# Four staging buffers instead of two, and values computed with keys on partitions, in an attention and ternary feed-forward layer on eight cores

## The edit

Three things change in the attention stage. Staged tiles go through four buffers: the two others lie in space of the attention output, later in the part of the global keys that is not yet filled. A next load is issued when the buffer's own last user is done, and the places of `stat`, `norm` and `abs` in the blocks are shifted. The value groups are computed with keys on partitions: the token tile of 128 is the stationary side and 128 weight columns move, so 16 products of 512 columns become 64 of 128 columns; ScalarE copies the result straight to its place, and the value transposes by DMA are gone. Some loads of the output projection's weights (`wo`) are issued later, and the loads of the pairs' weights no longer wait for transposed tokens from pair 3 on. The order of projection groups moves one key group of pair 1 ahead.

```diff
-        slots = {0: (), 1: (6, 7, 8), 13: (1, 2, 3, 5, 6, 8, 9, 11, 12),
-                 14: (1, 3, 5, 7, 9)}.get(p, (2, 3, 5))
...
-            at += [(c + 6, "stat", t), (c + 7, "stat", t + 1), (c + 9, "norm", t),
-                   (c + 10, "norm", t + 1), (c + 12, "stat", t + 2), (c + 13, "norm", t + 2),
-                   (c + 14, "stat", t + 3), (c + 15, "norm", t + 3)]
...
+                at += [(2, "stat", t), (3, "stat", t + 1), (5, "stat", t + 2),
+                       (7, "stat", t + 3), (9, "norm", t), (10, "norm", t + 1),
+                       (11, "norm", t + 2), (12, "norm", t + 3)]
+        slots = {0: (), 1: (5, 6, 7, 15, 17, 18), 13: (4, 6, 7, 8, 10, 11, 12),
+                 14: (1, 3, 5, 7)}.get(p, (12, 14, 16))
+        for k, i in enumerate(slots):
+            at.append((i, "abs", na))
+            room[na] = k % (2 if p > 12 else 3)
...
+            PLACE[u] = u[1] % 4 if u[0] == "stat" else ROOM[u[1]]
...
-    for b, tiles in ((end13 + 2, (8, 9, 10, 12)), (DONEAT["vg", 13, 0] + 1, (0, 1, 2, 3, 13, 14)),
-                     (DONEAT["v", 14, 2] + 1, (4, 5, 6, 7)),
+    for b, tiles in ((DONEAT["v", 13, 2] + 1, (8, 12)),
+                     (DONEAT["vg", 13, 0] + 1, (0, 1, 2, 3)),
+                     (DONEAT["v", 14, 2] + 1, (9, 10, 13, 14, 4, 5, 6, 7)),
...
-                i = t.matmul(pF[g.index % 2], w[:, dc * 128:(dc + 1) * 128], x,
-                             start=(dc == 0), stop=(dc == NDC - 1))
+                wd = w[:, dc * 128:(dc + 1) * 128]
+                if kind[0] == "v":
+                    for k in range(4):
+                        i = t.matmul(pF[g.index % 2][:, k * 128:(k + 1) * 128],
+                                     x[:, k * 128:(k + 1) * 128], wd,
+                                     start=(dc == 0 and k == 0),
+                                     stop=(dc == NDC - 1 and k == 3))
+                else:
+                    i = t.matmul(pF[g.index % 2], wd, x,
+                                 start=(dc == 0), stop=(dc == NDC - 1))
...
-                if VSEQ[g] >= 2:
-                    a.wait_ge(*turned(VALUES[VSEQ[g] - 2]))
-                a.activation(VT(g), pF[g.index % 2], AF.Copy).then_inc(*a_val.up(g))
+                if len(g.kind) == 2:
+                    dst = AB[:, 24576 + kt0(g) * 128:24576 + kt0(g) * 128 + 512]
...
+                a.activation(dst, pF[g.index % 2], AF.Copy).then_inc(*a_val.up(g))
...
-                y.dma_start(stage[q % 2], src).then_inc(*l_s[q % 2].up(q, 16))
-            def turn_values(h):
...
+                y.dma_start(stage(u), halves(src)).then_inc(*l_s[PLACE[u]].up(u, 16))
...
-                        sload(PLACE["stat", x] + 2)
+                        sload(NEXT.get(("stat", x)))
                     elif kind == "abs":
                         y.wait_ge(*v_abs.at(x))
-                        sload(PLACE["abs", x] + 2)
+                        sload(NEXT.get(("abs", x)))
```

More of the change, by code:

```diff
@@ L76, in plan @@
         names += [("q", p, 0), ("k", p, 0), ("v", p, 0)]
+        names += [("k", p, 1)]
         if p == 1:
             names += [("kg", 0, 0), ("vg", 0, 0)]
-        names += [("k", p, 1), ("v", p, 1), ("q", p, 1), ("k", p, 2), ("v", p, 2)]
+        names += [("v", p, 1), ("q", p, 1), ("k", p, 2), ("v", p, 2)]
         if p < NBLK:
@@ L100, in plan @@
         done.setdefault(b, []).append(g)
-    back, na = {}, 0
+    back, room, na = {}, {}, 0
     for p in range(NPAIR):
@@ L109, in plan @@
                    (2, "lnorm", 10), (3, "lnorm", 11)]
-            at += [(4, "stat", 0), (4, "stat", 1), (6, "norm", 0), (6, "norm", 1),
-                   (8, "stat", 2), (8, "stat", 3), (9, "norm", 2), (10, "norm", 3)]
-        slots = {0: (), 1: (6, 7, 8), 13: (1, 2, 3, 5, 6, 8, 9, 11, 12),
-                 14: (1, 3, 5, 7, 9)}.get(p, (2, 3, 5))
[L114 to L119, removed]
+            at += [(4, "stat", 0), (5, "stat", 1), (6, "stat", 2), (7, "stat", 3),
+                   (7, "norm", 0), (8, "norm", 1), (9, "norm", 2), (10, "norm", 3),
+                   (10, "stat", 4), (11, "stat", 5), (12, "stat", 6), (13, "stat", 7),
+                   (13, "norm", 4), (14, "norm", 5), (15, "norm", 6), (16, "norm", 7)]
         elif p < 13:
             t = 4 * p + 4
-            c = 2 if p == 1 else 0
-            at += [(c + 6, "stat", t), (c + 7, "stat", t + 1), (c + 9, "norm", t),
-                   (c + 10, "norm", t + 1), (c + 12, "stat", t + 2), (c + 13, "norm", t + 2),
-                   (c + 14, "stat", t + 3), (c + 15, "norm", t + 3)]
+            if p == 1:
+                at += [(8, "stat", t), (9, "stat", t + 1), (10, "stat", t + 2),
+                       (11, "stat", t + 3), (11, "norm", t), (12, "norm", t + 1),
+                       (13, "norm", t + 2), (14, "norm", t + 3)]
+            else:
[7 more added lines that the diff above has]
+            room[na] = k % (2 if p > 12 else 3)
+            na += 1
         at.sort(key=lambda u: u[0])
@@ L129, in plan @@
     assert na == NABS
-    return steps, runs, base, before, rest, share, done, back
-STEPS, RUNS, BASE, BEFORE, REST, SHARE, DONE, BACK = plan()
+    return steps, runs, base, before, rest, share, done, back, room
+STEPS, RUNS, BASE, BEFORE, REST, SHARE, DONE, BACK, ROOM = plan()
 NBLOCK = len(STEPS) // 2
 NITER = NBLOCK + 4
-STAGED = [u for n in range(NITER) for u in BACK.get(n, [])
-          if u[0] in ("stat", "abs")]
-PLACE = {u: i for i, u in enumerate(STAGED)}
+PLACE = {}
+NEXT = {}
+for n in range(NITER):
+    for u in BACK.get(n, []):
+        if u[0] in ("stat", "abs"):
+            PLACE[u] = u[1] % 4 if u[0] == "stat" else ROOM[u[1]]
+            for w in [w for w in PLACE if w != u and w not in NEXT and PLACE[w] == PLACE[u]]:
+                NEXT[w] = u
 GROUPS = BEFORE + REST
 DONEAT = {g[:3]: b for b, gs in DONE.items() for g in gs}
+ABSAT = {x: b for b, us in BACK.items() for kind, x in us if kind == "abs"}
 NORMAT = {x: b for b, us in BACK.items() for kind, x in us if kind == "norm"}
-VALUES = [g for g in GROUPS if g.kind[0] == "v"]
-VSEQ = {g: i for i, g in enumerate(VALUES)}
 FIND = {g[:3]: g for g in GROUPS}
@@ L157, in late @@
             b = DONEAT[kind, p - 1, part] + 1
-            if 2 <= p < 14:
-                b = max(b, NORMAT[4 * p - 1] + 1)
+            if p == 2:
+                b = max(b, NORMAT[7] + 1)
             at.setdefault(b, []).append((kind, p))
@@ L162, in late @@
         at.setdefault(DONEAT["kg", p, 0] + 2, []).append(("table", p + 1))
-    end13 = [e for p, qc, e in RUNS[:-4] if p == 15][-1]
-    for b, tiles in ((end13 + 2, (8, 9, 10, 12)), (DONEAT["vg", 13, 0] + 1, (0, 1, 2, 3, 13, 14)),
-                     (DONEAT["v", 14, 2] + 1, (4, 5, 6, 7)),
+    for b, tiles in ((DONEAT["v", 13, 2] + 1, (8, 12)),
+                     (DONEAT["vg", 13, 0] + 1, (0, 1, 2, 3)),
+                     (DONEAT["v", 14, 2] + 1, (9, 10, 13, 14, 4, 5, 6, 7)),
                      (RUNS[LASTG[1]][2] + 2, (11, 15))):
@@ L261, in build_nc @@
         VG = lambda kt: AB[:, 24576 + kt * 128:24576 + (kt + 1) * 128]
-        VGB = lambda kt: AB[:, 24576 + kt * 128:24576 + kt * 128 + 512].rearrange(
-            "p (k c) -> p k c", k=4)
         GAO = lambda qc: AB32[:, 16384 + qc * 1024:16384 + qc * 1024 + 512]
@@ L274, in build_nc @@
         KL = lambda p, c0, c1: MID[:, 2048 + p % 2 * 1536 + c0:2048 + p % 2 * 1536 + c1]
-        VT = lambda g: MID[:, 5120 + VSEQ[g] % 2 * 512:5632 + VSEQ[g] % 2 * 512]
         VL = lambda p, kt: MID[:, 7168 + p % 2 * 1536 + kt * 128:7296 + p % 2 * 1536 + kt * 128]
-        VLB = lambda p, third: MID[:, 7168 + p % 2 * 1536 + third * 512:
-                                   7680 + p % 2 * 1536 + third * 512].rearrange(
-                                       "p (k c) -> p k c", k=4)
         EX = lambda n: MID[:, 10240 + n % 4 * 1024:11264 + n % 4 * 1024]
         EX3 = lambda n: EX(n).rearrange("p (h q) -> p h q", h=2)
+        XLT3 = lambda x: XLT[x % 2].rearrange("p (h c) -> p h c", h=2)
         XLT = [MID[:, 14336:16384], XL2[:]]
@@ L291, in build_nc, with stage @@
         TRI3 = TRI[:].rearrange("p (h q) -> p h q", h=2)
-        stage = [XS[:, 0:2048], AUX32[:, 0:2048]]
-        pstage = stage + [AB32[:, 3072:5120], AB32[:, 5120:7168]]
+        halves = lambda x: x.rearrange("p (h c) -> p h c", h=2)
+        pairs2, pairs3 = AB32[:, 3072:5120], AB32[:, 5120:7168]
+        keys = halves(AB32[:, 8192:16384])
+        pstage = [halves(XS[:, 0:2048]), halves(AUX32[:, 0:2048]), halves(pairs2),
+                  halves(pairs3)]
+        def stage(u):
+            k = PLACE[u]
+            if u[0] == "stat":
+                p = u[1] // 4 - 1
+            else:
+                p = [p for p in range(NPAIR) if ABSAT[u[1]] >= BASE[p] + 4][-1]
+            if k == 2 and p >= 6:
+                return keys[:, :, 0:1024]
+            if k == 3 and p >= 10:
+                return keys[:, :, 1024:2048]
+            return pstage[k]
```

(89 more changed lines are left out.)

## The computation

```python
def attn(x):                       # x [1, 8192, 2048], 32 heads of 64
    q, k, v = (heads(x @ W.T) for W in (Wq, Wk, Wv))
    q, k = apply_rope(q, k, pos, pos)
    # heads 0..29: blocks of 1024 queries, keys from 512 before the block, causal
    out_local = sliding_window_attention_blockwise(q[:, :30], k[:, :30], v[:, :30], 1024)
    # heads 30, 31: all 8192 keys, causal
    out_global = global_attention(q[:, 30:], k[:, 30:], v[:, 30:])
    return concat(out_local, out_global) @ Wo.T + bo

def bitlinear(x, w):               # ternary weights, gamma over the whole matrix
    gamma = mean(abs(w))
    return x @ clip(round(w / (gamma + 1e-8)), -1, 1).T

def ffn(x):
    return bitlinear(sigmoid(bitlinear(x, w1)) * bitlinear(x, w2), w3)

x = x + layernorm(attn(layernorm(x)))
x = x + layernorm(ffn(layernorm(x)))
```

## Where the time went without the edit

| stretch, us | stage | PE busy | DVE busy | ACT busy | PE clock | DMA share | GB/s |
|---|---|---|---|---|---|---|---|
| 0 to 110 | own tokens, first pair | 65.33 | 73.04 | 37.09 | 0.95 | 0.83 | 206 |
| 110 to 330 | attention | 189.09 | 136.26 | 101.75 | 0.95 | 0.79 | 191 |
| 330 to 600 | attention | 233.20 | 163.86 | 136.57 | 0.94 | 0.75 | 178 |
| 600 to 900 | attention | 272.83 | 187.01 | 158.18 | 0.96 | 0.81 | 187 |
| 900 to 1000 | attention | 82.84 | 53.69 | 46.33 | 0.91 | 0.85 | 193 |
| 1000 to 1150 | last pairs, output projection | 118.08 | 62.55 | 55.29 | 0.89 | 0.63 | 165 |
| 1150 to 2143 | output projection, feed-forward | 969.95 | 611.81 | 97.80 | 0.99 | 0.74 | 251 |

### Its profile

How to read it: one execution, slowest core, us unless ns; L and a number is a source line. 1 busy time by engine, 2 the same in 40 slices (tenths; PEclk the granted TensorE clock), 3 DMA queues, 4 the chain that set the end, 5 groups by cost and what they waited for, 6 DMA issues and landing times.

```text
span 2143.2 us, 29025 instructions; the slowest of 8 cores (2124.2 to 2143.2 us)
## 1 busy us (share of the span) xinstructions
PE 1931.3 (90%) x9816; PEld 820.2 (38%) x10006; DVE 1288.2 (60%) x1688; ACT 633.0 (30%) x884; POOL 152.9 (7%) x224
## 2 busy tenths in 40 slices
PE   3887998888989898977789999999999999999998
PEld 2332333333333333322234444444444444444443
DVE  6656665666656666555426566664688886345546
ACT  3333555454555454553523411111100000000000
POOL 0101111111111111111100000000000000000000
PEclk9998999999999999998989999999999999999999
DMA  9768876778767878879735598999599995547726
GB/s 260 159 150 212 194 199 164 183 181 182 193 174 184 193 182 181 208 171 216 183 107 196 188 315 306 330 315 332 197 307 318 324 326 197 177 136 238 255 85 211
DMA packets 242463, 462.29 MB, mean 216 GB/s; under 512 B 166032, under 2 KB 166288, under 8 KB 202256
## 3 DMA queue, kind: packets, MB, share of 16 engines
q1 hardware_dynamic: 231760, 423.19, 64.9%
q0 software_dynamic: 10560, 37.23, 10.4%
HBM read 437.69 MB, written 16.78 MB: 212 GB/s over the span
## 4 chain that ended last, share of the span: by engine, by line
PE 55%; DMA 17%; DVE 15%; SPq 4%; issue 4%; ACT 3%; another core or an unknown queue 1%; DVEq 0%; ACTq 0%; POOL 0%; POOLq 0%
PE pSA L634 7%; PE pSB L634 7%; PE pG L499 5%; DMA XS<-w_t 5%; PE pT L499 5%; DMA AUX<-w_t 4%; DMA AUX<-x_glob 4%; PE pDN L634 4%; PE pAV L634 4%; PE pT L634 4%; PE pG L634 4%; SPq L1217 3%; DMA XS<-x_glob 3%; DVE BNL L676 3%; DVE AS L717 3%
## 5 line engine op out<-in xcount | busy, mean ns | idle before, releaser
L1025 ACT ACTIVATE MID<-pSA,BIA 128x1024 bf16<-128x1024 f32 x212 | 222.0, 1047 | 397.6 <-PE pSA L519 335.1
L499 PE MATMUL pG<-XA,WQS 128*128 128x512 bf16 x969 | 254.4, 402 | 71.3 <-DVE MID L708 58.8
L499 PE MATMUL pT<-XA,WQS 128*128 128x512 bf16 x910 | 230.9, 394 | 45.8 <-DVE MID L708 43.3
L1025 ACT ACTIVATE MID<-pSB,BIA 128x1024 bf16<-128x1024 f32 (+1 forms) x212 | 207.3, 978 | 0.0
L717 DVE TENSOR_REDUCE AS<-XA 128x1 f32<-128x2048 f32 x82 | 186.2, 2278 | 0.0
L499 PEld LDWEIGHTS pG<-XA,WQS 128*128 128x128 bf16 x1008 | 94.6, 102 | 214.0 <-issue 128.0
L634 PE MATMUL pSA<-MID,WQS 128*128 128x512 bf16 x721 | 164.7, 384 | 4.1 <-DVE XA L815 3.3
L499 PEld LDWEIGHTS pT<-XA,WQS 128*128 128x128 bf16 x944 | 88.9, 100 | 178.5 <-issue 90.3
L541 PE MATMUL pDN<-MID,ONB 128*64 128x512 bf16 (+3 forms) x848 | 153.5, 364 | 0.0
L634 PE MATMUL pSB<-MID,WQS 128*128 128x512 bf16 x659 | 147.8, 379 | 0.7
L537 PE MATMUL pAV<-MID 128*64 128x512 bf16 (+1 forms) x600 | 111.3, 371 | 13.6 <-DVE AB L730 10.6
(11 more groups left out here) (237 smaller groups left out, 2728.4 us busy)
## 6 DMA issues: line engine op xcount, KB each, us to landing
XA<-w_t SPq DMA_DIRECT2D x145, 1024.0 KB, 11.1
XS<-w_t SPq DMA_DIRECT2D x72, 1024.0 KB, 7.9
AUX<-w_t SPq DMA_DIRECT2D x47, 1024.0 KB, 6.6
XS<-x_glob SPq DMA_DIRECT2D x28, 1024.0 KB, 7.3
AUX<-x_glob SPq DMA_DIRECT2D x28, 1024.0 KB, 6.7
WQS<-wk_t POOLq DMA_DIRECT2D x16, 512.0 KB, 12.8
XA<-x_glob SPq DMA_DIRECT2D x8, 1024.0 KB, 5.4
r<-XA SPq DMA_DIRECT2D x8, 1024.0 KB, 3.9
```

Source lines behind the costliest of these rows:

```text
L499: i = t.matmul(pF[g.index % 2], w[:, dc * 128:(dc + 1) * 128], x, start=(dc == 0), stop=(dc == NDC - 1))
L1025: a.activation(EX3(n)[:, :, s.o:512], pS3[n % 2][:, :, s.o:512], AF.Exp, bias=(bg_c if s.p == 15 else bl_c)(s.qc, s.kt), scale=0.125).then ...
```

## Measured

Faster: a run takes 3.4% less time than it did.

The changed kernel takes 2070.84 us, the median of its runs, against 2139.35 us before: a ratio of 0.9662, 95% interval 0.9628 to 0.9695, which is 72 us of 2140. (Now and then an execution of either kernel, with the cores of one die at a lower clock, takes longer; ratios leave those out.) The profiled execution took 2070.84 us; its slowest core is core 0 again, with a span of 2069.3 us, 73.9 us less than before.

A forecast was written before the change was run, and what follows sets the result against it. TensorE was taken to set the pace from 110 to 1000 us, busy 778 of 890 us. The terms -77 - 25 + 10 + 12 sum to -80 us, so about 2060 us, 80% range 2015 to 2110.

The forecast's parts named there:

- 80% of the waits on the rotary embedding go, 77 us: 110 to 1000 us: four buffers and new places remove 80% of TensorE's 96.5 us of rotary embedding waits, 77 us gained.
- The higher clock brings 25 us: TensorE, 110 to 1000 us: each long wait lowers the clock, about 1.7 us lost; 24 waits make 41 us, 25 counted.
- The short products add 10 us: 61 value groups: 64 short products take 3.6 us against 3.4 us for 16 long ones; 10 us added.
- The forecast's way to a slower kernel: Value groups: weight load not hidden behind 128 columns, about 6 us instead of 3.4 us; about 2190 us; slower 0.09.
- The turns by DMA matter only as load on the DMA, and that and the late output projection tiles cost 12 us: DMA, 0.75 to 0.85 busy: value transposes leave it, shorter stage asks more, eight output projection tiles load late; 12 us added.

## Review

### Why the prediction held, and what its sum left out

The prediction was right in direction and size: about 2060 us, between 2015 and 2110, and 2070.84 us was measured. The main cause of the gain is the one it named: VectorE stands less in front of staged tiles that haven't landed, 115.3 us in place of 198.1 between 110 and 1000 us, and so TensorE's waits for VectorE to empty a projection bank fell there from 96.5 to 28.6 us; from 70 us to the output projection TensorE's idle time fell by 67.6 us, which is the whole of the 67.1 us by which that stretch got shorter. Below, the old and the new order are the places of VectorE's statistics, normalisations and sums in the blocks before and after the change, and a turn is the DMA transpose of a value group.

That the total came out so near was luck. The prediction gave the buffers and the new order together 102 us (77 and 25) and charged 22 us for the new way to make values and the later weight loads (10 and 12). Measured, four buffers and the new order with the values still turned took 2139.2 us, a ratio to the kernel before of 0.9981: a gain of some 4 us, within the noise. Making the values without turns brought the other 68 us. So one term was about 98 us too good and the other about 90 us too bad. Neither part makes the measured gain by itself: short products without turns, alone on the kernel before, gave 26 us. Where the order lets them work, the buffers are worth much more: with the old order of VectorE's work and the values still turned (and the change's small shifts of weight loads and of one projection group) they took the kernel to 2027.7 us, 5.4% below the kernel before in the same comparison. Point by point:

- *80% of the waits on the rotary embedding go, 77 us.* In the trace 68 us went, 70%. The mechanism is right, the size nearly so. But of the reason given, that four buffers and the new order give each load three blocks or more, the second half was wrong. The new order of the work costs: with the old order, four buffers and short products the kernel took 2008.3 us, 62 us less than the change, and TensorE's waits on the rotary embedding were 8.3 us in all. The prediction counted blocks between one use of a buffer and the next, and didn't ask when the queue would come to issue the load. The new order puts a pair's four normalisations in successive blocks; each is followed by a transpose in the sync engine's queue, and in a bunch all but the first hold that queue for about 6 us. A buffer that was free at 550.0 us got its next load issued at 557.6 us, and the statistics waited 5.9 us for it; such waits on this buffer came to 68.0 us. Moving the last two normalisations two and three blocks later gave 2034.5 us. That places some 38 of the 62 us in the bunch; of the other 24 us the cause stays open.
- *The higher clock brings 25 us.* The mean granted clock from 70 us to the output projection rose from 0.93 to 0.96 of 2.4 GHz. 7% of 1018 us and 4% of 951 us are 71 and 38 us of withheld full-clock time, 33 us apart; part of that is idle time, which a clock doesn't shorten. TensorE's busy time stayed level though about 14 us of products were added. So 25 us fits, between 14 and 33; it was not measured by itself. That a wait lowers the clock is seen once more in the changed kernel: after waits of 2.0 and 2.4 us close together 44 short products took 4.24 us at a mean granted clock of 0.59, and elsewhere, with no wait before them, 2.63 us at 1.00.
- *The short products add 10 us.* 16 long products in their place, with the turn left out, gave a ratio lower by 0.0065, about 14 us. Each short product started 0.056 us after the last, weight load and all, just as the 128-column transposes that TensorE makes in the kernel before had shown (16 in 1.06 us). The forecast's way to a slower kernel, a weight load not hidden behind 128 columns, didn't come. Its price of about 2190 us didn't follow from its condition either: 2.6 us more in each of 61 groups is 159 us, so with the waits mostly left it would have been near 2300. The Trainium skill ("TensorE: Matmul & The Clock Gate", Back-to-back issue gap) gives about 81 ns per product of 128 columns in a sustained stream of weight loads and products, and 131 ns for 512 columns. By an estimate from that page a value group would have gone from 2.1 to 5.2 us and the 61 groups would have cost 190 us. The trace disagrees: 44 in a row ran at 56 ns, the long ones at 214 ns, and the measurement decides.
- *The turns by DMA matter only as load on the DMA, and that and the late output projection tiles cost 12 us.* This term was wrong. The late tiles cost nothing that the trace shows: from the first product of the output projection on, TensorE was busy for 51.74 of the next 51.85 us. And doing without the turns was a gain, not next to nothing. With the short products' own cost taken off it was 18 us (rough) with the old order and four buffers, 26 us with two buffers, and 68 us with the new order. Long products left unturned, against the same kernel with the turns, price the turns at the new order by themselves: 82 us. The path is shown only in part. Each turn stands in the queue until ScalarE has made its copy, and at a pair's end a turn stood between two stage loads, which went out 2.07 us apart and 0.47 us without it; the waits for the second of these tiles were 43.6 us with the turns and 8.3 us without. How much of the 82 us that is stays open, and so does the share of the DMA's load, on which the term was built.

So the sum came out through two errors that nearly met: the turns were worth far more than was thought, and the new order gave back over half of what the buffers bring, 62 of some 110 us.

### What to carry to other kernels

A buffer's lead is not the number of blocks between its uses but the time from the issue of its next load to that load's use; what passes between its release and the issue is lost. Read it from the issuing queue's timeline, where waits and transposes in front of the load count. When buffers and the order of the work change together, run each with the other left alone: here the order hid more than half of what the buffers gave, and all of it while the values were still turned by DMA. The Trainium skill ("Trainium Kernel Development and Optimization", Best Practices) advises to double-buffer so that DMA overlaps with compute; here two buffers left 198 us of VectorE's waits from 110 to 1000 us (55.6, 53.0, 47.7 and 41.8), and two more, with the work in its old order, took 5% off the kernel.

### What the runs showed of the hardware

A DMA transpose of a tile of 128 x 2048 occupies the queue that issues it, and plain loads behind it in program order wait that long. In the changed kernel, core 0, the 41 that began less than 3 us after another one had left the queue held it for 4.1 to 7.7 us, mostly about 6; the 14 that began more than 10 us after held it for 1.3 to 3.2 us, mostly about 2. A plain load of 1 MB mostly held the queue for 0.3 to 1.5 us.
